# First attention of a two-layer hybrid: output and sum banks that alternate by tile, and a fold in two parts

**Profiler page.** How to read it: one execution, slowest core, us unless ns; L and a number is a source line. 1 busy time by engine, 2 the same in 40 slices (tenths; PEclk the granted TensorE clock), 3 DMA queues, 4 the chain that set the end, 5 groups by cost and what they waited for, 6 DMA issues and landing times. The chain is left out here.

```text
span 2921.6 us, 70982 instructions
## 1 busy us (share of the span) xinstructions
PE 2667.5 (91%) x24258; PEld 1843.1 (63%) x24258; DVE 2334.0 (80%) x4825; ACT 2139.6 (73%) x3183; POOL 955.2 (33%) x875
## 2 busy tenths in 40 slices
PE   5879999999999999978889999999999958999998
PEld 2343333333333334435578988989889857999998
DVE  6848888888889898866767777777777736999997
ACT  1269999999999999961067767777677745777775
POOL 1300000000000000000034544545445456999997
PEclk9999999999999999989999999999999978999999
DMA  2279101010101010013000000000000016777775
GB/s 108 81 217 324 50 2 31 3 31 2 31 2 31 2 31 2 2 54 117 26 10 25 23 25 23 26 24 22 24 24 26 22 50 200 223 221 220 226 226 130
DMA packets 169351, 212.95 MB, mean 73 GB/s; under 512 B 15872, under 2 KB 153472, under 8 KB 167040
## 3 DMA queue, kind: packets, MB, share of 16 engines
q1 hardware_dynamic: 154560, 190.32, 21.4%
q0 software_dynamic: 14528, 19.40, 3.2%
HBM read 133.49 MB, written 76.19 MB: 72 GB/s over the span
## 5 line engine op out<-in xcount | busy, mean ns | idle before, releaser
L489 ACT ACTIVATE big<-ps,big 128x1024 f32<-128x1024 f32 x1024 | 1052.8, 1163 | 38.9 <-PE ps L588 37.7
L588 PE MATMUL ps<-big 128*32 128x512 f16 x8192 | 571.7, 381 | 40.6 <-DVE big L520 17.3
L601 PE MATMUL ps<-big 128*32 128x512 f32 x4096 | 538.0, 595 | 46.2 <-ACT big L477 45.7
L588 PEld LDWEIGHTS ps<-big 128*32 128x32 f16 x8192 | 234.8, 97 | 527.9 <-issue 328.9
L544 DVE TENSOR_TENSOR big<-big 128x1024 f32<-128x1024 f32 x320 | 396.6, 1239 | 98.9 <-ACT big L489 78.6
L1029 POOL TENSOR_TENSOR w_parts<-extra,w_parts 128x512 fp32r<-128x512 f32 x256 | 328.7, 1289 | 442.0 <-ACT w_parts L1219 439.1
L546 DVE TENSOR_TENSOR big<-big 128x1024 f32<-128x1024 f32 x320 | 396.3, 1238 | 11.0
L453 POOL COPY big<-big 128x512 f32 (+1 forms) x16 | 22.4, 1401 | 1098.6 <-DVE big L527 1098.6
L1621 POOL TENSOR_TENSOR e_parts<-big,e_parts 128x512 fp32r<-128x512 f32 x228 | 306.8, 1827 | 29.7 <-ACT e_parts L1714 29.7
L1203 ACT ACTIVATE big<-ps 128x512 f32<-128x512 f32 x256 | 149.6, 596 | 213.4 <-PE ps L1086 178.4
L1084 PE MATMUL ps<-v_hi,w_parts 128*128 128x256 f32 x1024 | 305.8, 299 | 0.1
(11 more groups left out here) (202 smaller groups left out, 5919.9 us busy)
## 6 DMA issues: line engine op xcount, KB each, us to landing
big<-w_in SPq DMA_DIRECT2D x78, 1024.0 KB, 7.9
x_slots<-big SPq DMA_DIRECT2D x34, 1040.0 KB, 12.2
big<-qk_scr SPq DMA_DIRECT2D x64, 256.0 KB, 6.4
big<-x_slots SPq DMA_DIRECT2D x39, 260.0 KB, 2.8
qk_scr<-big SPq DMA_DIRECT2D x64, 128.0 KB, 1.9
big<-b_in SPq DMA_DIRECT2D x39, 128.0 KB, 8.1
big<-x_in SPq DMA_DIRECT2D x8, 512.0 KB, 8.4
big<-xT_in SPq DMA_DIRECT2D x4, 1024.0 KB, 10.7
```

The lines of the kernel that those rows point to most:

```text
L489: nc.scalar.activation(probs[:, g % RING_P, 2 * (u % 2):2 * (u % 2) + 2, :], ps[:, at:at + 2, :], ACT.Exp, bias=bound[hb]).then_inc(exp_do ...
L588: last = nc.tensor.matmul(ps[32 * j:32 * j + 32, at + a, :], kst[hb][:, P * k + 32 * j:P * k + 32 * j + 32], qst[hb][:, 2048 * half + 512 ...
L601: last = nc.tensor.matmul(ps[32 * j:32 * j + 32, PS_O, :], vh[hb][:, 4 * r + j, :], probs[:, g % RING_P, j, :], start=(r == 0), stop=(r == ...
```

**Timings so far.**

| | us |
|---|---|
| median of three runs | 2922.34 (2920.66 to 2924.56) |
| the profiled execution, by its own time | 2923.43 |
| its span in the trace | 2921.6 |
| ScalarE's exponentials of this attention (L489), busy | 1052.8 |
| their idle time before, all of it | 38.9 |
| TensorE's scores (L588), busy | 571.7 |
| TensorE's value products (L601), busy | 538.0 |
| their idle time before, for ScalarE's copy (L477) | 45.7 |

**Reference program.**

```python
xf = x.reshape(b, c, hw)                       # 1, 256, 4096
qkv = jnp.einsum('oc,bcs->bos', w_qkv, xf).reshape(b, 3, heads, d, hw)
q, k, v = (qkv[:, 0], qkv[:, 1], qkv[:, 2])
q, k = _l2norm(swapaxes(q, -2, -1)), _l2norm(swapaxes(k, -2, -1))
attn = softmax(jnp.einsum('bhsd,bhtd->bhst', q, k) * temperature, axis=-1)
out = jnp.einsum('bhst,bhtd->bhsd', attn, v)
```

**Patch.** Numerator and denominator banks swap from tile to tile: the output of tile t goes to bank 6 + t % 2, its TensorE sums to bank 7 - t % 2. The first value product of a tile waits for VectorE's add of the sums of the tile before, and the first of its sums for ScalarE's copy. VectorE does that add ahead of the next tile's first group. The fold moves from group 6 to group 8; its numerator part runs before the first score pair of the group and its denominator part after it, each with a semaphore of its own. VectorE does its part of the fold before group 7's adds.

```diff
-    FOLD_AT = 6
+    FOLD_AT = 8
...
-    PS_O, PS_D = 6, 7
+
+    def out_bank(t):
+        return 6 + t % 2
+
+    def sum_bank(t):
+        return 7 - t % 2
...
             def fold(n):
-                dve.wait_ge(fold_done, n + 2)
+                dve.wait_ge(num_folded, n + 1)
                 at = 2 * (FOLD_PLACE % RING_S)
                 nc.vector.transpose(numT.rearrange("p (j d) -> p j d", d=D),
                                     ps[:, at, :].rearrange("p (c j) -> p j c", j=SUB)).then_inc(turn_done, 1)
+                dve.wait_ge(fold_done, n + 2)
                 nc.vector.transpose(denT.rearrange("p (j d) -> p j d", d=D),
                                     ps[:, at + 1, :].rearrange("p (c j) -> p j c", j=SUB)).then_inc(turn_done, 1)
...
                     for g in range(GROUPS * t, GROUPS * (t + 1)):
-                        if g == FOLD_AT and not first_run:
+                        if g == FOLD_AT - 1 and not first_run:
                             fold(n - 1)
+                        if g % GROUPS == 0:
+                            if t > 0:
+                                add_pe_sums(n, t - 1)
+                            elif not first_run:
+                                add_pe_sums(n - 1, TILES - 1)
                         if not by_pe(g):
...
                             first = False
-                        if g % GROUPS == 0:
-                            if t > 0:
-                                add_pe_sums(n, t - 1)
-                            elif not first_run:
-                                add_pe_sums(n - 1, TILES - 1)
...
             def weighted(n, hb, g):
...
                 if r == 0:
-                    pe.wait_ge(o_copied, n * TILES + (t + 1))
+                    pe.wait_ge(den_done, n * TILES + (t + 1))
                 for j in range(4):
-                    last = nc.tensor.matmul(ps[32 * j:32 * j + 32, PS_O, :], vh[hb][:, 4 * r + j, :],
+                    last = nc.tensor.matmul(ps[32 * j:32 * j + 32, out_bank(t), :], vh[hb][:, 4 * r + j, :],
...
             def summed(n, g):
...
                 if r == PE_SUMS[0]:
-                    pe.wait_ge(den_done, n * TILES + (t + 1))
+                    pe.wait_ge(o_copied, n * TILES + (t + 1))
...
+            def fold(bank, w, a):
+                for t in range(TILES):
+                    last = nc.tensor.matmul(ps[32 * t:32 * t + 32, bank, :], w, a[:, 512 * t:512 * t + 512],
+                                            start=True, stop=True, tile_position=(0, 32 * t))
+                return last
+
+            def fold_num(n):
                 pe.wait_ge(o_copied, n * TILES + (TILES + 1))
+                fold(2 * (FOLD_PLACE % RING_S), cst[:, C_FOLD:C_FOLD + D], outT).then_inc(num_folded, 1)
+
+            def fold_den(n):
                 pe.wait_ge(den_done, n * TILES + (TILES + 1))
...
+                fold(2 * (FOLD_PLACE % RING_S) + 1, ones, den).then_inc(fold_done, 1)
...
-                    if g == FOLD_AT and not first_run:
+                    folding = g == FOLD_AT and not first_run
+                    if folding:
                         ring_free(n, FOLD_PLACE)
-                        fold(n - 1)
+                        fold_num(n - 1)
                     scores(n, hb, half, 2 * g)
+                    if folding:
+                        fold_den(n - 1)
+                        scores(n, hb, half, 2 * g + 1)
...
                         weighted(m, mb, w)
-                    scores(n, hb, half, 2 * g + 1)
+                    if not folding:
+                        scores(n, hb, half, 2 * g + 1)
```

More of the change, by code:

```diff
@@ L410, in attention_0 @@
     o_copied, den_done, acc_done = sem("o_copied"), sem("den_done"), sem("acc_done")
-    fold_done, image_done, rden_done = sem("fold_done"), sem("image_done"), sem("rden_done")
+    num_folded, fold_done, image_done, rden_done = sem("num_folded"), sem("fold_done"), sem("image_done"), sem("rden_done")
     quot_done, turn_done = sem("quot_done"), sem("turn_done")
@@ L476, in copy_out @@
                     act.wait_ge(fold_done, n + 1)
-                nc.scalar.activation(outT[:, 512 * t:512 * t + 512], ps[:, PS_O, :], ACT.Copy).then_inc(o_copied, 1)
+                nc.scalar.activation(outT[:, 512 * t:512 * t + 512], ps[:, out_bank(t), :], ACT.Copy).then_inc(o_copied, 1)
             def run(n, hp, hb, half):
@@ L509, in add_pe_sums @@
                 d = den[:, 512 * t:512 * t + 512]
-                nc.vector.scalar_tensor_tensor(out=d, in0=ps[:, PS_D, :], scalar=1.0 / D, in1=d,
+                nc.vector.scalar_tensor_tensor(out=d, in0=ps[:, sum_bank(t), :], scalar=1.0 / D, in1=d,
                                                op0=ALU.mult, op1=ALU.add).then_inc(den_done, 1)
             def fold(n):
-                dve.wait_ge(fold_done, n + 2)
+                dve.wait_ge(num_folded, n + 1)
                 at = 2 * (FOLD_PLACE % RING_S)
@@ L610, in summed @@
                 if r == PE_SUMS[0]:
-                    pe.wait_ge(den_done, n * TILES + (t + 1))
+                    pe.wait_ge(o_copied, n * TILES + (t + 1))
                 for j in range(4):
-                    last = nc.tensor.matmul(ps[32 * j:32 * j + 32, PS_D, :], ones, probs[:, g % RING_P, j, :],
+                    last = nc.tensor.matmul(ps[32 * j:32 * j + 32, sum_bank(t), :], ones, probs[:, g % RING_P, j, :],
                                             start=(r == PE_SUMS[0]), stop=(r == PE_SUMS[-1]), tile_position=(0, 32 * j))
                 last.then_inc(pv_done, 1)
-            def fold(n):
+            def fold(bank, w, a):
[4 more added lines that the diff above has]
+            def fold_num(n):
                 pe.wait_ge(o_copied, n * TILES + (TILES + 1))
+                fold(2 * (FOLD_PLACE % RING_S), cst[:, C_FOLD:C_FOLD + D], outT).then_inc(num_folded, 1)
+            def fold_den(n):
                 pe.wait_ge(den_done, n * TILES + (TILES + 1))
[L622 to L627, removed]
+                fold(2 * (FOLD_PLACE % RING_S) + 1, ones, den).then_inc(fold_done, 1)
             def run(n, hp, hb, half):
@@ L652, in _ @@
                     summed(RUNS - 1, g)
-            fold(RUNS - 1)
+            fold_num(RUNS - 1)
+            fold_den(RUNS - 1)
 def layer_norm_tiles(nc, block, ctx, name, tok, normT, eps, cst, ps, stage, small, add, rows, use=None):
```

**Effect.** New time over old: 1.0358, so slower.

The changed kernel takes 3026.36 us (median of 4, 3023.0 to 3031.18) against 2922.77 us before: a ratio of 1.0358, 95% interval 1.0345 to 1.0371, so 104 us slower. The forecast of slower held; the time lies 31 us above the top of the range. The profiled execution's span is 3025.0 us.

The account below looks back on a forecast made before the run. The prediction took ScalarE's exponentials to set the first attention's pace, with tile starts newly waiting for VectorE's add. Ordinary tiles' 43 us plus fold tiles' 13 us gave +56 us, hence 2978 us, range 2950 to 2995.

Parts of the forecast that it names:

- The forecast of slower: Whole kernel: slower than before, chance 0.86, at 2978 us.
- the sum of 56 us: First attention: 43 us over 48 ordinary tiles plus 13 us over 15 fold tiles, +56 us.
- the two terms that it had: First attention: ordinary tiles 0.9 us longer, 43 us in 48; fold tiles 0.9 us worse, 13 us in 15.
- That the swap of banks turns a late, harmless add into the gate of every tile: Tile's first value product: waits for VectorE's add of the previous tile's sums, starting 1.1 us later.
- The ordinary tile of 17.5 us: Tile without a fold: about 10.9 + 6.6 = 17.5 us, 0.9 more, 43 us over 48 tiles.
- The fold's stall "not won but moved": Fold's tile: fold before group 7's adds delays the next value product; 19.8 us against 18.9, 13 us over 15.
- The way to the other side that the forecast named: Tile starts undelayed if VectorE's add ended before ScalarE's copy: two thirds of 35.5 us idle back, 2899 us; faster 0.08.

**Why the prediction was right in its main mechanism and wrong in its size.**

The main cause: with alternating banks the first value product of a tile writes the bank that still holds the previous tile's sums, and must wait until VectorE has added them, which VectorE did only after the adds of the tile's last group. TensorE waited 123.9 us for that add, the scores queued behind the product, and ScalarE, which sets the pace, idled 136.7 us before its exponentials in place of 38.9. With the banks fixed again and the rest of the change kept the kernel took 2893.63 us, against 3026.36 with the change and 2922.77 before. With the add moved ahead of the last group's adds, and the banks still alternating, it took 2901.08 us.

The step that failed is the sum of 56 us, against 104 us measured: it left out a term of 28 us, the fall of TensorE's clock behind the waits, and sized the two terms that it had too small.

- **That the swap of banks turns a late, harmless add into the gate of every tile: right.** The forecast put the product's start 1.1 us later relative to the adds. In the trace the product starts 6.75 us behind the start of VectorE's group 6, where it was 5.53 us.
- **The ordinary tile of 17.5 us: mis-sized, 17.76 at full clock.** The forecast let the stretch from the tile's start to VectorE's group 6 shrink by about 0.1 us and put 6.6 us behind it. It stayed at 11.01 us, and the adds and waits behind it took 6.75 us, with a gap of 0.19 us between two dependent VectorE operations where 0.13 us had been set aside for all gaps. Before, two such tiles in three took 16.57 us and one 16.68, so a tile lost about 1.15 us and not 0.9: over 48 tiles 55 us in place of 43.
- **The fold's stall "not won but moved": right in kind, somewhat small.** Around the fold ScalarE's gaps, up to 0.74 us before, fell to 0.18 us, and with fixed banks the rest of the change, mostly the split fold, won 29 us. With alternating banks the fold stands ahead of the add, and ScalarE idles 4.27 us at the next tile's start. The forecast gave the fold's tile 19.8 us against 18.9 before, 0.9 us more. The traces show 19.39 us before in the first twelve of 15 and 20.21 after, or 21.05 in the six of them where GpSimd copies a new head at the same time; in the last three it is 20.30 against 19.12. Together that is 18 us in place of 13. In the six, VectorE's addition of the two halves of its sums takes 1.52 or 1.53 us, not 0.69. The Trainium skill, GPSIMD Engine Reference, section "Specifications", says that GpSimd shares its SBUF interfaces with VectorE and contends there with VectorE operations that read two SBUF inputs; the trace agrees, as the addition of 1.52 us starts at 809.09 and GpSimd's copy of 1.03 us at 809.04.
- **The sum of 56 us: it left out a term, TensorE's clock.** In 20 of some 60 tiles a wait of 2.06 to 3.63 us is followed by a stretch at the lower clock, as from 832.9 to 836 us with 0.54 granted. A tile without a fold that has one takes 19.45 us in place of 17.76. With TensorE kept busy by repeated scores during the same waits the granted clock was 1.00 from 300 us to the end of the attention, in place of 0.97, and the kernel took 2998.68 us: 28 us are the clock's, net of anything that the repeats cost. The Trainium skill, TensorE: Matmul & The Clock Gate, section "HAM oscillation — how this bites in real kernels", tells of a TensorE that is throttled in long waits between bursts and begins the next burst cold; the trace agrees for some of the waits, and shows the fall behind waits as short as 2.06 us.

So 55 us of ordinary tiles, 18 us of tiles with a fold and 28 us of clock make 101, beside 104 measured. The tile terms are worked out from the starts of single tiles; the 28 us are the difference of two measured times, and the 76 us that it leaves for the waiting at full clock stand beside the 73 of the tile terms.

The way to the other side that the forecast named, VectorE's add ending before ScalarE's copy would have, for 2899 us, is what moving the add ahead of the last group's adds gave: 2901.08 us. It took a change of VectorE's order that this change did not make.

**What to carry to other kernels.**

When buffers swap roles, list for each reader when it finishes, not only whether it exists: a reader that was late for free becomes the gate of the next tile. Move that read ahead of the work that need not come first, or leave the buffers alone; here one add placed earlier was worth 125 us (3026.36 to 2901.08). And where a change leaves TensorE waiting for some microseconds again and again, add a term for its clock, here more than a quarter of the loss.

**What the runs showed of the hardware that was not expected.**

TensorE's clock fell behind waits as short as 2.06 us, but not behind each: of tiles that began after a wait of 2.06 or 2.07 us some took 17.76 us and some 19.45, and of the six that began after a wait of 3.63 us one kept the full clock. Score pairs repeated in the wait, 32 or 64 matmuls each time, kept it up, and the kernel with 2560 matmuls more was 28 us faster than the one without.
